# Recurrence on the distance to the past mean, and the embedding's product and sum on GpSimd

## The diff under test

The weighted sum of the recurrence is carried as the distance from the newest value to the mean of the past: first differences of `val`, a scan of them, one product with the share of the present minus one, and one sum. Two operations for each of the two channel halves stand between scan and output product instead of three. The embedding's product and sum move from VectorE to GpSimd for sequences 2 and up, two rounds ahead; sequences 0 and 1 stay on VectorE. On ScalarE the normalization `norm0(b + 2)` changes its place in the round. `x_in` and one array change places in memory, and stores of `s` are issued one round earlier against the loads.

```diff
@@ sync: one store less held back @@
-            store_s(1)
+            store_s(0)
             with sp.Fori(5, NB) as b:
                 x_free(b)
-                wait_run(sp, S["s_out"], (b - 3) * 16)
                 load_x(b)
-                store_s(b - 3)
+                store_s(b - 4)
                 copy_x(b - 5)
+            store_s(NB - 4)
@@ gpsimd @@
+            def embed_scale(b):
+                wait_run(pool, S["x0_ready"], b + 1)
+                if not (isinstance(b, int) and b == 2):
+                    wait_run(pool, S["moments_begun"], b)
+                pool.tensor_tensor(x_in, x_in, over_j(w0_bc), ALU.mult).then_inc(S["scaled0"], 1)
+            def embed_shift(b):
+                wait_run(pool, S["scaled0"], b + 1)
+                wait_run(pool, S["mixr1_done"], b)
+                if not (isinstance(b, int) and b < 4):
+                    wait_run(pool, S["s_out"], (b - 3) * 16)
+                pool.tensor_tensor(tile_row(b)..., x_in, over_j(b0_bc), ALU.add).then_inc(S["embedded"], 1)
...
                 if listing:
                     add_to_list(b, 0)
+                if further and not first:
+                    embed_scale(b + 2)
                 if ahead:
                     rstd1(b + 1)
                 if listing:
                     add_to_list(b, 1)
                 if not ahead:
                     zero_rows()
+                if further and not first:
+                    embed_shift(b + 2)
                 rstd2(b)
@@ scalar, round_ @@
                 if ffn:
                     relus(b - 1, 0, 1)
                     squares(b - 1, 0)
+                if further and not first:
+                    norm0(b + 2)
                 logs(b)
...
                 if ahead:
                     affine1(b + 1)
-                    if further:
-                        norm0(b + 2)
                     take_kvr(b + 1, 0, 2)
...
+                if first:
+                    norm0(2)
@@ vector, wkv_mix (each line for both channel halves) @@
                     kept: pp[1:] = E1 * -0.5 + 0.5
-                    fresh: E1 = (E1 + 1) * val
-                    means: yy[1:] = scan(pp[1:], E1, mult, add)
-                    news:  val = val * 2 - yy[0:SEQ]
-                    steps_to: E2 = (E2 + 1) * val
-                    sums: E2 = yy[0:SEQ] * 2 + E2
+                    steps: E1[1:] = val[1:] - val[:-1]
+                    dist: lb[1:] = scan(pp[0:SEQ], E1, mult, add)
+                    back: E2 = (E2 - 1) * lb[1:]
+                    sums: E2 = val * 2 + E2
@@ vector, wkv @@
                 wkv_state(b)
-                if ahead:
-                    embed_scale(b + 1)
+                first = isinstance(b, int) and b == 0
+                if first:
+                    embed_scale(1)
                 extra(b, 0)
                 wkv_gap(b)
+                if first:
+                    embed_shift(1)
                 if ahead:
-                    embed_shift(b + 1)
                     moments1(b + 1)
-                    if further:
-                        fetch(b + 2)
+                    if first:
+                        fetch(2)
+                    if further and not first and not (isinstance(b, int) and b == NB - 3):
+                        fetch(b + 3)
```

More of the change, by code:

```diff
@@ L41 @@
 R_PEXP, R_COUNTS, R_SEL, R_ONEHOT, R_KEPT, R_ALL = 9, 13, 18, 30, 31, 54
-WKV_STEPS = 16
+WKV_STEPS = 14
 PARAMS = ["ln1_w", "ln1_b", "ln2_w", "ln2_b", "decay", "first", "tmk", "tmv", "tmr", "cmk", "cmr"]
@@ L146, in rwkv_times_moe @@
         lb = [part(SEQ + 1) for _ in range(CH)]
-        yy = [part(SEQ + 1) for _ in range(CH)]
+        x_in = part(J * C).rearrange("p (j c) -> p j c", j=J)
         att = part(CH * SEQ).rearrange("p (c t) -> p c t", c=CH)
@@ L153, in rwkv_times_moe @@
         moe_end = at[0]
-        x_in = part(J * C).rearrange("p (j c) -> p j c", j=J)
         mixB_r = part(CH * SEQ).rearrange("p (c t) -> p c t", c=CH)
@@ L219, in rwkv_times_moe @@
         probs_turned routed pads_out list_cur list_scattered list_in w1_in w2_in
-        x_in x_out s_out fetched x0_ready scaled0 embedded moments_step ln1_stats cf1_ready hn1_ready tr1_done
+        x_in x_out s_out fetched x0_ready scaled0 embedded moments_step moments_begun ln1_stats cf1_ready hn1_ready tr1_done
         h1_ready mix1_step mix1_done mixr1_done proj_done kvr_ready wkv_step pre_done relu2_done exp_done att_done o_done
@@ L239, in wait_run @@
                 eng.sem_inc(S["waited"])
+        over_j = lambda a: a[:].rearrange("p (o c) -> p o c", o=1).to_broadcast([P, J, C])
         xT_k = xT.rearrange("(k p) t -> p k t", p=P)
@@ L320, in _ @@
             for b in range(ROUTER_ROUNDS):
-                if b + 2 == 4:
-                    store_s(0)
-                    sp.wait_ge(S["s_out"], 16)
                 x_free(b + 2)
@@ L413, in rstd @@
                 st.end()
+            def embed_scale(b):
[8 more added lines that the diff above has]
+                    wait_run(pool, S["s_out"], (b - 3) * 16)
+                pool.tensor_tensor(tile_row(b).rearrange("p (j c) -> p j c", j=J), x_in, over_j(b0_bc), ALU.add
+                                   ).then_inc(S["embedded"], 1)
             def rstd1(b):
@@ L425, in zero_rows, with round_ @@
                 ins.then_inc(S["rows_zeroed"], 1)
-            def round_(b, listing=False, ahead=True):
+            def round_(b, listing=False, ahead=True, further=True):
+                first = isinstance(b, int) and b == 0
                 if listing:
                     add_to_list(b, 0)
+                if further and not first:
+                    embed_scale(b + 2)
                 if ahead:
@@ L446, in _ @@
             round_(LIST_ROUND, listing=True)
-            with pool.Fori(LIST_ROUND + 1, NB - 1) as b:
+            with pool.Fori(LIST_ROUND + 1, NB - 2) as b:
                 round_(b, listing=True)
-            round_(NB - 1, listing=True, ahead=False)
+            round_(NB - 2, listing=True, further=False)
+            round_(NB - 1, listing=True, ahead=False, further=False)
             def gather(t, i, columns=slice(0, 2 * C), source=xs_rows[:, :]):
@@ L674, in _ @@
             round_(NB - 2, further=False)
-            round_(NB - 1, ahead=False)
+            round_(NB - 1, ahead=False, further=False)
             relus(NB - 1, 0, 1)
@@ L985, in _ @@
                 v.memset(pp[c][:, 0:1], -1e38)
-                v.memset(lb[c][:, 0:1], 0.0)
-                ins = v.memset(yy[c][:, 0:1], 0.0)
+                ins = v.memset(lb[c][:, 0:1], 0.0)
             ins.then_inc(S["columns_set"], 1)
@@ L998, in prepare @@
                 v.wait_ge(S["weights_in"], 16 * 4)
-                v.tensor_scalar(wo.rearrange("p k n -> p (k n)"), wo.rearrange("p k n -> p (k n)"), 0.125, None, ALU.mult)
+                v.tensor_scalar(wo.rearrange("p k n -> p (k n)"), wo.rearrange("p k n -> p (k n)"), 0.25, None, ALU.mult)
                 v.tensor_scalar(wfv.rearrange("p k n -> p (k n)"), wfv.rearrange("p k n -> p (k n)"), 0.5, None,
@@ L1254, in fetch, with moments @@
                               ).then_inc(S["fetched"], 1)
-            def moments(b, mv, st, ready):
+            def moments(b, mv, st, ready, begun=None):
                 xs = tile_row(b)
@@ L1259, in moments @@
                     ins = v.bn_stats(bnst[:, j], xs[:, j * C:(j + 1) * C])
+                    if j == 0 and begun:
+                        ins.then_inc(S[begun], 1)
                 st.then(ins)
@@ L1268, in moments1 @@
                 wait_run(v, S["embedded"], b + 1)
-                moments(b, mv1, st, "ln1_stats")
+                moments(b, mv1, st, "ln1_stats", "moments_begun")
                 st.end()
@@ L1337, in wkv_mix @@
                 v.wait_ge(S["kvr_ready"], b * (3 * CH) + 3 * CH)
-                kept, fresh = [], []
+                kept, steps = [], []
                 for c in range(CH):
@@ L1343, in wkv_mix @@
                     st.wait(kept[c])
-                    fresh.append(st.then(v.scalar_tensor_tensor(E1[:, c], E1[:, c], 1.0, val[:, c], ALU.add, ALU.mult)))
-                means = []
+                    steps.append(st.then(v.tensor_tensor(E1[:, c, 1:SEQ], val[:, c, 1:SEQ], val[:, c, 0:SEQ - 1],
+                                                         ALU.subtract)))
+                dist = []
                 for c in range(CH):
[L1347 to L1350, removed]
-                for c in range(CH):
[L1352 to L1360, removed]
+                    st.wait(steps[c])
+                    dist.append(st.then(v.tensor_tensor_scan(lb[c][:, 1:SEQ + 1], pp[c][:, 0:SEQ], E1[:, c],
+                                                             0.0, ALU.mult, ALU.add)))
+                wait_run(v, S["now_done"], b * CH + CH)
+                back = []
+                for c in range(CH):
+                    st.wait(dist[c])
```

(27 more changed lines are left out.)

## The program it belongs to

```python
xn = layernorm(x)                               # no weights
# RWKV block, for each sequence
x0 = ln(xn, ln0_w, ln0_b)                       # "embedding"
h  = ln(x0, ln1_w, ln1_b); xx = time_shift(h)
k, v, sr = (h mixed with xx) @ Wk, @ Wv, sigmoid(@ Wr)
def step(carry, kt, vt):                        # over the 512 tokens, per channel
    aa, bb, pp = carry
    ww = u + kt; p = maximum(pp, ww)
    e1 = exp(pp - p); e2 = exp(ww - p)
    y = (e1 * aa + e2 * vt) / (e1 * bb + e2)
    ww2 = pp + w; p2 = maximum(ww2, kt)
    e1 = exp(ww2 - p2); e2 = exp(kt - p2)
    return (e1 * aa + e2 * vt, e1 * bb + e2, p2), y
x2 = x0 + (sr * wkv) @ Wo
h2 = ln(x2, ln2_w, ln2_b)
s  = x2 + sigmoid(xr2 @ Wfr) * (square(relu(xk2 @ Wfk)) @ Wfv)
g  = silu(experts(xn))                          # each token goes to one expert
out = x + s * g
```

## The kernel as it stood

| what | before |
|---|---|
| median of 3 runs | 1146.2 us (1146.09 to 1147.34) |
| the profiled execution: its own time, its span | 1145.82 us, 1144.0 us |
| TensorE (PE) busy, share of the span | 1056.0 us, 92% |
| VectorE (DVE) | 878.3 us, 77% |
| ScalarE (ACT) | 627.6 us, 55% |
| GpSimd (POOL) | 353.9 us, 31% |
| mean granted TensorE clock | 0.98 of full speed |
| one embedding product, one sum on VectorE (128x1024) | 1.20 us, 1.22 us |
| chain that ended last: PE, DVE, issue, ACT | 55%, 14%, 14%, 11% |

### Profiler output for the unedited kernel

How to read it: one execution, slowest core, us unless ns; L and a number is a source line. 1 busy time by engine, 2 the same in 40 slices (tenths; PEclk the granted TensorE clock), 3 DMA queues, 4 the chain that set the end, 5 groups by cost and what they waited for, 6 DMA issues and landing times.

```text
span 1144.0 us, 19481 instructions
## 1 busy us (share of the span) xinstructions
PE 1056.0 (92%) x5152; PEld 835.4 (73%) x5153; DVE 878.3 (77%) x1988; ACT 627.6 (55%) x1085; POOL 353.9 (31%) x403
## 2 busy tenths in 40 slices
PE   5689999999999999999998698989899999999997
PEld 5358777677766777767775577667788888888886
DVE  5899797988989889898898868786426666666664
ACT  2647466685765857658574557647333333433332
POOL 3122313100001000010000537364406555555563
PEclk9889999999999999999999899999999999999999
DMA  9422230110101101011010101053503333323220
GB/s 305 159 89 93 92 110 0 38 47 10 55 0 55 55 0 55 0 55 55 1 56 1 56 1 56 1 184 107 204 19 107 91 95 97 102 90 97 88 75 15
DMA packets 60054, 80.44 MB, mean 70 GB/s; under 512 B 7774, under 2 KB 47327, under 8 KB 60002
## 3 DMA queue, kind: packets, MB, share of 16 engines
q1 hardware_dynamic: 48658, 54.69, 14.7%
q0 software_dynamic: 11360, 25.32, 7.3%
HBM read 65.17 MB, written 26.49 MB: 80 GB/s over the span
## 4 chain that ended last, share of the span: by engine, by line
PE 55%; DVE 14%; issue 14%; ACT 11%; POOL 4%; DMA 1%; DVEq 1%; ACTq 0%; SPq 0%; POOLq 0%
PE psM L946 11%; PE psM L815 11%; PE psKV L875 11%; PE psM L957 5%; PE psR L957 5%; ACT arena L596 3%; PE psM L827 3%; DVE arena L1282 2%; POOL sorted_list L400 2%; PE psT L780 2%; ACT arena L600 2%; PE psT L936 2%; PE psR L736 2%; ACT L580 1%; ACT L574 1%
## 5 line engine op out<-in xcount | busy, mean ns | idle before, releaser
L875 PE MATMUL psKV<-arena 128*128 128x256 f32 x1024 | 236.0, 384 | 3.4 <-ACT arena L600 1.7
L875 PEld LDWEIGHTS psKV<-arena 128*128 128x128 f32 x1024 | 193.8, 192 | 42.6 <-issue 14.8
L815 PE MATMUL psM<-arena 128*128 128x512 f32 x384 | 174.2, 600 | 1.0
L407 POOL TENSOR_SCALAR lnw<-mv 128x4 f32<-128x4 f32 x32 | 8.8, 275 | 484.5 <-DVE mv L1263 484.3
L946 PE MATMUL psM<-arena 128*128 128x128 f32 x1152 | 144.3, 279 | 0.1
L946 PEld LDWEIGHTS psM<-arena 128*128 128x128 f32 x1152 | 135.8, 193 | 4.2 <-issue 1.8
L690 ACT ACTIVATE arena<-arena,info_t 128x256 f32<-128x256 f32 x72 | 43.1, 600 | 161.9 <-DVE info_t L1441 153.6
L815 PEld LDWEIGHTS psM<-arena 128*128 128x128 f32 x384 | 70.7, 192 | 81.7 <-issue 80.1
L467 POOL DMA_INDIRECT out_dram<-arena,out_idx x72 | 88.5, 1229 | 95.8 <-DVE row_idx L1436 81.9
L1282 DVE SCALAR_TENSOR_TENSOR arena<-arena,vecs 128x512 f32<-128x512 f32 x160 | 108.7, 746 | 0.0
L845 PE MATMUL psM<-mix_hi,wfk_hi 128*128 128x512 f32 x256 | 103.6, 405 | 2.5 <-ACT mix_hi L589 1.3
(11 more groups left out here) (191 smaller groups left out, 2006.4 us busy)
## 6 DMA issues: line engine op xcount, KB each, us to landing
desk<-in_x SPq DMA_DIRECT2D x16, 512.0 KB, 5.0
arena<-in_x SPq DMA_DIRECT2D x16, 512.0 KB, 3.8
desk<-in_xT SPq DMA_DIRECT2D x16, 512.0 KB, 4.1
xs_rows<-s_ring SPq DMA_DIRECT2D x16, 512.0 KB, 3.2
xs_rows<-in_x SPq DMA_DIRECT2D x16, 512.0 KB, 4.3
desk<-in_W SPq DMA_DIRECT2D x8, 512.0 KB, 8.3
arena<-in_W SPq DMA_DIRECT2D x8, 512.0 KB, 7.5
out_dram<-arena,out_idx POOLq DMA_INDIRECT x72, 2.8
```

Source lines behind the costliest of these rows:

```text
L815: ins = pe.matmul(psM[:, u % 3, :], w[:, k, c * P:(c + 1) * P], mixA[:, m, k, :], start=(k == 0), stop=(k == CH - 1))
L875: ins = pe.matmul(psKV[:, j // 2, (j % 2) * C:(j % 2 + 1) * C], kf2[:, h, j * P:(j + 1) * P], wfv[:, h, :], start=(h == 0), stop=(h == HC ...
```

## A guess before measuring

The prediction took one loop through ScalarE, VectorE, TensorE and ScalarE again, 47.5 us a turn, to set the steady rounds. Its terms, 9 + 2.5 + 5 - 2 = 14.5 us more, gave an expected 1160 us, between 1144 and 1172.

## Timing with the edit

Change in run time: +3.0%.

| | before | after |
|---|---|---|
| median of 4 runs | 1146.77 us (1146.09 to 1148.85) | 1181.36 us (1179.99 to 1184.95) |
| ratio, 95% interval | | 1.0303 [1.0277, 1.033] |
| span of the profiled execution | 1144.0 us | 1179.5 us |
| VectorE busy | 878.3 us | 850.2 us |
| GpSimd busy | 353.9 us | 424.2 us |

The account below looks back on a forecast made before the run.

Parts of the forecast that it names:

- The normalization's 2.07 us are no longer free: ScalarE, steady rounds: four activations, 2.07 us together, now stand gapless between square and table load; output projection ends 2 us later.
- 1.3 us in each of rounds 4 to 10, 9 us: Steady rounds: later output projection, partly absorbed by the residual's slack of about 0.7 us; 1.3 us more each, 9 us.
- 0.8 us in rounds 1 to 3, 2.5 us in all: Early rounds, where VectorE is fuller: 0.8 us more in each, 2.5 us together.
- 1.7 us in each of rounds 11 to 13, 5 us: Late rounds: 1.7 us more each, 5 us; with the list, GpSimd's product stands ahead of coefficients already delaying ScalarE 3.12 us.
- 2 us gained in rounds 14 and 15, which have no such normalization: Last two rounds, without the moved normalization: the shorter recurrence gains about 2 us.

## Looking back

### Why the prediction was right in its direction and wrong in its size

The prediction expected 1160 us, between 1144 and 1172; the kernel took 1181.4 us. The main cause of the loss is the normalization of x on ScalarE, moved ahead of the logs of the recurrence. With almost all of GpSimd's arithmetic left out and the normalization at its new place the kernel took 1171.8 us. With the normalization at its old place, and GpSimd's product and sum made to run beside VectorE's residual (the sum with the output projection) and statistics, it took 1140.3 us. Both have the new recurrence, the new places in memory and the new order of the stores. The difference is about 31 us, the waits for x with it; the one-round-earlier copy of the statistics and the place of GpSimd's product change along with the normalization and were not tried alone. GpSimd's arithmetic adds 9.6 us (1181.4 against 1171.8), by what it holds up on VectorE and by holding the buffer of x longer. The new recurrence alone takes off 5.2 us (1141.0 against 1146.2).

- **The normalization's 2.07 us are no longer free.** Right. It stood ahead of an idle stretch of 5.35 us, and after the change it stands back to back with the square and the table load. The steady rounds went from 47.53 to 49.18 us.
- **1.3 us in each of rounds 4 to 10, 9 us.** The mechanism was right, the size too small: 12.3 us. The prediction let VectorE's lateness of 0.7 us behind the output projection absorb a third of the 2.07 us. With the shorter recurrence alone this slack was used up: the steady round fell by 0.36 us to 47.17, and the residual then waited 0.62 us for the output projection. From there the full 2.01 us come on top (49.18), and 2.01 less 0.36 gives the 1.65 us of a steady round.
- **0.8 us in rounds 1 to 3, 2.5 us in all.** This is the step that failed: up to the residual of round 3 the loss is 23.3 us. The prediction counted the normalization's duration and not what it waits for. Ahead of the logs it is first to need x, and x is loaded only when GpSimd's sum has freed the buffer. In round 1 the load was issued at 96.82 us, hardly later than before the change (95.56), but ScalarE was ready for it at 92.58 us instead of 109.22, and it lost 7.84 us. In round 2 the load stood behind the router's loads in SyncE's queue, and ScalarE lost 2.04 us. The idle TensorE then ran part of the hidden layer at a lower granted clock (mean 0.70 from 105 to 115 us, against 1.00 in round 1 before). The 7.84 us are not the order's alone. In the same order with almost all of GpSimd's arithmetic left out the wait was 3.36 us; with round 0's normalization put back, so that GpSimd's two operations ran 17 us earlier, it was gone, but only 5.4 us returned, as those operations met two other scans. Of the 23.3 us, 7.5 went with GpSimd's arithmetic; another 15.2 lie between that kernel and the one that took 1140.3 us, which is 0.6 us behind the kernel before at this point.
- **No term for GpSimd beside VectorE.** This is the second thing that the sum left out. The prediction moved 1.2 us operations to GpSimd and priced neither their duration there, 2.39 us, nor what they do to VectorE. Between the residuals of rounds 0 and 1 two scans took 6.66 us instead of 2.34. With the normalization back at its old place the product met VectorE's mixes in each steady round, 6.16 us instead of 4.06, and early on product and sum met two scans, 6.44 us instead of 2.33; the kernel stayed at 1156.3 us. Made to wait for the mixes, and with the early pair moved away from the scans, the same work left the mixes at 4.06 us and the kernel took 1140.3 us.
- **1.7 us in each of rounds 11 to 13, 5 us.** Too large: 2.4 us. GpSimd's product ahead of the coefficients was to lengthen ScalarE's waits for them. One grew, from 8.26 to 10.15 us; those of 3.12 and 2.80 us became 0.99 us and none.
- **2 us gained in rounds 14 and 15, which have no such normalization.** About right: 2.5 us.

The Trainium skill, page "SBUF — State Buffer", section "Who interferes with whom", says that a VectorE instruction with two inputs in SBUF contends with a GpSimd instruction that reads SBUF, that one in a two-port mode contends with GpSimd as well, and that the one that comes later is blocked until the other ends. The traces agree on the two inputs: mixes (6.16 us instead of 4.06) and scans (6.66 instead of 2.34) are held, while the residual, which reads one input from PSUM, keeps its 1.22 us. Of operations with one input, the statistics keep their 1.40 us, but a copy of 128x8 took 1.08 us instead of 0.17 beside the product, and two operations with a scalar of 128x512 took 2.06 us instead of 0.76; whether these were in a two-port mode no run here shows.

What stays open: what the later issue of the stores costs while the normalization stands ahead of the logs. In round 2 it held GpSimd's sum until 194.4 us, where the mixes that the sum waits for otherwise had ended at 186.3, and no run changed that order alone. With the normalization back and GpSimd's two operations beside the residual and the statistics the stores have the new order too; the sum then waited 5.33 us, and from the residual of round 2 to that of round 3 it took 52.98 us against 51.78 with the recurrence alone. So by itself the order of the stores can account for little of the early loss. That round 2's slower matmuls (0.63 us instead of 0.39, at a granted clock of 0.53 from 162.5 to 169.5 us) come from the 4.19 us without work ahead of them was read from the trace and not tried.

### What to carry to other kernels

When an operation is moved ahead of another in an engine's queue, price not only its duration but also everything that it waits for: from then on all behind it waits for that too; here the first rounds, where loads queue up, showed it most. An elementwise operation moved to GpSimd is not free by being off VectorE: of the places tried here it cost nothing beside a sum that reads PSUM and beside statistics, and it held up mixes, scans, a copy and operations with a scalar. Look in the timeline for what runs beside it, and put the semaphore accordingly. A change of several parts can hide a gain: here the recurrence's 0.5% under a net loss of 3%.

### What the runs showed of the hardware

- Beside one product of GpSimd (128x1024, two inputs, 2.70 us there) VectorE's six mixes took 2.1 us longer; two scans beside the product and the sum (5.5 us together) lost 4.1 to 4.3 us. GpSimd's sum took 3.14 us there instead of 2.35.
- Operations of VectorE with one input in SBUF can be held as well: beside the product a copy of 128x8 took 1.08 us instead of 0.17, and two operations with a scalar of 128x512 took 2.06 us instead of 0.76. Four statistics kept 1.40 us, and a sum with one input in PSUM 1.22 us.
- GpSimd needs 2.39 us for the product that takes VectorE 1.20 us. The Trainium skill, page "GPSIMD Engine Reference", section "Engine selection", puts a two-input elementwise operation at about twice VectorE's time; the traces agree, at 1.99.
- After 10.65 us without work TensorE's matmul of 128x512 took 0.63 us at a granted clock of 0.50, where it had taken 0.39 us at 1.00; from 111.15 us on it took 0.39 to 0.40 us again.
